# A graph convolution stage with another layout of its late units, other buffer counts and another order of work

**Profile.** The page is one execution under the profiler, slowest core; times in us unless marked ns, Lnnn a source line. Parts: engine busy times, 40 slices in busy tenths (PEclk is TensorE's granted clock), DMA queues, the critical chain, the costliest instruction groups (busy, mean ns, idle before and its releaser), DMA issues. The chain is left out here.

```text
span 1461.4 us, 18651 instructions; the slowest of 8 cores (1454.9 to 1461.4 us)
## 1 busy us (share of the span) xinstructions
PE 1249.8 (86%) x6597; PEld 901.2 (62%) x6597; DVE 1020.7 (70%) x2032; ACT 643.5 (44%) x1050; POOL 334.5 (23%) x332
## 2 busy tenths in 40 slices
PE   3689888898699983986899999989699999999973
PEld 1255555556556662864899999966455554655543
DVE  2766676665669935455999999655668867788733
ACT  3355444444333312332977777726323344423432
POOL 0000000000000070543333222110023556435541
PEclk9789999999799965897999999999679999999985
DMA  8999988820400000001999999510000000000000
GB/s 273 303 323 319 321 286 290 296 101 22 144 1 0 1 1 1 1 19 27 186 211 176 166 170 182 104 55 1 10 1 1 1 1 1 1 2 1 1 1 12
DMA packets 44187, 146.54 MB, mean 100 GB/s; under 512 B 8377, under 2 KB 18904, under 8 KB 40769
## 3 DMA queue, kind: packets, MB, share of 16 engines
q1 hardware_dynamic: 30993, 101.06, 21.1%
q0 software_dynamic: 13104, 44.31, 16.4%
HBM read 144.93 MB, written 0.43 MB: 99 GB/s over the span
## 5 line engine op out<-in xcount | busy, mean ns | idle before, releaser
L1516 PE MATMUL ga_acc<-h_hi,ga_e_lo 128*128 128x258 f32 (+1 forms) x676 | 194.4, 288 | 7.8 <-DVE ga_e_lo L1447 6.2
L2313 POOL TENSOR_TENSOR X<-X 128x624 f32<-128x624 f32 (+12 forms) x124 | 161.2, 1300 | 170.4 <-ACT X L2462 169.5
L1518 PE MATMUL ga_acc<-h_hi,ga_e_hi 128*128 128x258 f32 (+1 forms) x676 | 192.0, 284 | 0.0
L1517 PE MATMUL ga_acc<-h_lo,ga_e_hi 128*128 128x258 f32 (+1 forms) x676 | 191.8, 284 | 0.0
L403 PE MATMUL gc_acc<-gc_cols,gc_xs 128*128 128x512 f32 x312 | 147.8, 626 | 32.7 <-DVE gc_xs L498 23.4
L2462 ACT ACTIVATE X<-at_psR 128x832 f32<-128x832 f32 (+6 forms) x132 | 97.5, 738 | 144.4 <-PE at_psR L2404 71.5
L1516 PEld LDWEIGHTS ga_acc<-h_hi,ga_e_lo 128*128 128x128 f32 (+1 forms) x676 | 128.5, 190 | 10.6 <-DVE ga_e_lo L1447 7.5
L1517 PEld LDWEIGHTS ga_acc<-h_lo,ga_e_hi 128*128 128x128 f32 (+1 forms) x676 | 128.7, 190 | 0.0
L1518 PEld LDWEIGHTS ga_acc<-h_hi,ga_e_hi 128*128 128x128 f32 (+1 forms) x676 | 128.3, 190 | 0.0
L403 PEld LDWEIGHTS gc_acc<-gc_cols,gc_xs 128*128 128x128 f32 x312 | 62.0, 201 | 105.1 <-issue 92.9
L1436 DVE SCALAR_TENSOR_TENSOR ga_ring<-ga_ab,f 128x512 f32<-128x512 f32 (+1 forms) x182 | 120.7, 707 | 3.2 <-ACT ga_ab L1379 3.2
(11 more groups left out here) (363 smaller groups left out, 2534.9 us busy)
## 6 DMA issues: line engine op xcount, KB each, us to landing
gc_rows<-in_adj SPq DMA_DIRECT2D x26, 1664.0 KB, 10.6
ga_ring<-in_adj_blocks POOLq DMA_DIRECT2D x78, 512.0 KB, 8.0
gc_cols<-in_adjT SPq DMA_DIRECT2D x26, 768.0 KB, 13.0
gc_raw<-in_adj_blocks SPq DMA_DIRECT2D x39, 512.0 KB, 6.1
gc_raw<-in_adj_tail SPq DMA_DIRECT2D x13, 256.0 KB, 5.1
ga_ring<-in_adj_tail POOLq DMA_DIRECT2D x13, 256.0 KB, 5.6
hy_win<-in_in_wT SPq DMA_DIRECT2D x1, 2336.0 KB
X<-in_x SPq DMA_DIRECT2D x1, 1408.0 KB
```

What stands on the lines that cost most here:

```text
L1516: pe.matmul(to, lo, h_hi[0:r, 2 * k + j, :], start=(k + j == 0), stop=False)
L1517: pe.matmul(to, hi, h_lo[0:r, 2 * k + j, :], start=False, stop=False)
L1518: ins = pe.matmul(to, hi, h_hi[0:r, 2 * k + j, :], start=False, stop=last)
L2313: eng.tensor_tensor(to, to, got, ALU.add).then_inc(done, 1)
```

**Timings so far.**

| what | before |
|---|---|
| time, median of 3 runs (range) | 1482.57 us (1467.1 to 1483.53) |
| profiled execution: time / span of its slowest core | 1463.57 us / 1461.4 us |
| TensorE / VectorE / ScalarE busy, whole span | 1249.8 / 1020.7 / 643.5 us |
| first work of the next stage on GpSimd (the convolution has ended) | 378.0 us |
| moved by DMA in the first 380 us | 92.61 MB |
| adj by rows, one load per tile | 26 x 1664 KB |
| adj transposed, early columns | 26 x 768 KB |
| late units, full blocks / tail blocks, one load per pair of tiles | 39 x 512 KB / 13 x 256 KB |
| one half of a row maximum on VectorE (L510) | 1879 ns, 52 of them |
| queue of the loads: waits for a raw buffer / for a row buffer | 199.7 us in 24 waits / 42.3 us in 22 waits |

**Computes.**

```python
def _L0_gnn_ref(x, adj, W, b):
    D = jnp.sum(adj, axis=1)
    d_inv_sqrt = jnp.power(D + 1e-09, -0.5)
    adj_norm = adj * d_inv_sqrt[:, None] * d_inv_sqrt[None, :]
    h = adj_norm @ x
    out = h @ W.T + b
    return jax.nn.relu(out)
...
x = x + _L0_gnn_ref(_layernorm(x, axis=-1), adj, L0_gnn_W, L0_gnn_b)
```

**Change tried.** Late units are laid out in a new input so that each partition's part of a unit is one run (8 KB for a full one) and one load; the raw ring has three places instead of two, the ring of early columns three instead of four. Tokens are loaded in four pieces instead of three, two of them within the loop. On ScalarE and VectorE both halves of a unit come ahead of the row sums and row maxima, and in the tail VectorE takes a finished unit and its tokens before it prepares the unit after next.

```diff
@@ -171,18 +171,19 @@
            (26, range(15, 18)), (27, range(18, NT))]
 
 
-def stage_gcn(nc, X, mv1, amax, ident, x_in, adj, adjT, adj_blocks, adj_tail, wT, bias):
-
-
-    ROWS, COLS, RAW, HALF, XS, XR = 3, 4, 2, 2, 4, 10
-    PIECES = [(0, 4), (4, 14), (14, NT - 1)]
-    STATS_IN = [range(0, 1), range(1, 4), range(4, 9), range(9, 14), range(14, 20), range(20, NT)]
+def stage_gcn(nc, X, mv1, amax, ident, x_in, adj, adjT, adj_late, wT, bias):
+
+
+    ROWS, COLS, RAW, HALF, XS, XR = 3, 3, 3, 2, 4, 10
+    PIECES = [(0, 2), (2, 6), (6, 14), (14, NT - 1)]
+    STATS_IN = [range(0, 1), range(1, 2), range(2, 4), range(4, 6), range(6, 10), range(10, 14), range(14, 18),
+                range(18, 22), range(22, NT)]
     LAST_UNIT = len(GCN_UNITS)
     with ExitStack() as ctx:
         m = Mem(nc, ctx)
         rows = m.sb("gc_rows", [P, ROWS, NP])
         cols = m.sb("gc_cols", [P, COLS, WIDE_EARLY])
-        raw = m.sb("gc_raw", [P, RAW, 4, BLK])
+        raw = m.sb("gc_raw", [P, RAW, 4 * BLK])
         u_hi = m.sb("gc_u_hi", [P, HALF, 4, BLK], F32R)
         u_lo = m.sb("gc_u_lo", [P, HALF, 4, BLK], F32R)
         xs = m.sb("gc_xs", [P, XS, DM])
@@ -228,6 +229,11 @@
             tiles = GCN_CHUNKS[GCN_UNITS[n][0]]
             return [slice(0, tiles // 2), slice(tiles // 2, tiles)]
 
+        def unit_of(ring, n):
+
+            g, b = GCN_UNITS[n]
+            return ring[:, 0:GCN_CHUNKS[g] * GCN_LATE[b][1]].rearrange("p (j i) -> p j i", j=GCN_CHUNKS[g])
+
         def units_before_chunk(g):
             return 4 * g
 
@@ -250,19 +256,17 @@
 
                     if t >= COLS:
                         sp.wait_ge(tile_used, t - COLS + 1)
-                    sp.dma_start(cols[:, t % COLS, :], adjT[t * P:(t + 1) * P, 0:WIDE_EARLY]
+                    sp.dma_start(cols[:, t % COLS, :], adjT[t * P:(t + 1) * P, :]
                                  ).then_inc(cols_loaded[t % COLS], 16)
 
                 def load_unit(n):
 
                     g, b = GCN_UNITS[n]
-                    k0, k1, w = GCN_FIRST[g] // 2, GCN_FIRST[g + 1] // 2, GCN_LATE[b][1]
-                    src = adj_blocks[3 + b, k0:k1] if b < 3 else adj_tail[k0:k1]
+                    j, w = GCN_CHUNKS[g], GCN_LATE[b][1]
+                    at = GCN_FIRST[g] * LATE_COLS + j * GCN_LATE[b][0]
                     if n >= RAW:
                         sp.wait_ge(u_lo_ready, 2 * (n - RAW + 1))
-                    for k in range(k1 - k0):
-                        ins = sp.dma_start(raw[:, n % RAW, 2 * k:2 * k + 2, 0:w], src[k]
-                                           ).then_inc(raw_loaded[n % RAW], 16)
+                    sp.dma_start(raw[:, n % RAW, 0:j * w], adj_late[:, at:at + j * w]).then_inc(raw_loaded[n % RAW], 16)
 
                 load_x(0)
                 load_rows(0)
@@ -271,15 +275,16 @@
                 load_x(1)
                 load_cols(1)
                 load_rows(2)
-                load_x(2)
-                sp.wait_ge(x_zero, 1)
-                sp.dma_start(X[0:LAST, NT - 1, :], x_in[(NT - 1) * P:N, :]).then_inc(x_loaded[2], 16)
                 load_cols(2)
                 for s in range(NT):
                     if s + 3 < NT:
                         load_rows(s + 3)
-                    if s + 3 < NT:
                         load_cols(s + 3)
+                    if s < 2:
+                        load_x(s + 2)
+                    if s == 1:
+                        sp.wait_ge(x_zero, 1)
+                        sp.dma_start(X[0:LAST, NT - 1, :], x_in[(NT - 1) * P:N, :]).then_inc(x_loaded[3], 16)
                     if s == 8:
                         sp.dma_start(w_sb[:, :, :], wT.rearrange("(c p) o -> p c o", p=P)).then_inc(w_loaded, 16)
                         sp.dma_start(b_sb[:, :], row_on_all(bias)).then_inc(w_loaded, 16)
@@ -321,13 +326,12 @@
                 def unit_high(n, half):
 
                     w = GCN_LATE[GCN_UNITS[n][1]][1]
-                    pairs = [GCN_CHUNKS[GCN_UNITS[v][0]] // 2 for v in range(n % RAW, n + 1, RAW)]
                     if half == 0:
-                        act.wait_ge(raw_loaded[n % RAW], 16 * sum(pairs))
+                        act.wait_ge(raw_loaded[n % RAW], 16 * (n // RAW + 1))
                         if n >= HALF:
                             act.wait_ge(unit_full, 2 * (n - HALF + 1))
                     js = halves(n)[half]
-                    act.activation(u_hi[:, n % HALF, js, 0:w], raw[:, n % RAW, js, 0:w],
+                    act.activation(u_hi[:, n % HALF, js, 0:w], unit_of(raw[:, n % RAW, :], n)[:, js, :],
                                    ACT.Copy).then_inc(u_hi_ready, 1)
 
                 def evacuate(b):
@@ -367,18 +371,18 @@
                         square_root(s + 2)
                     if 0 <= n:
                         unit_high(n, 0)
-                    if 1 <= n <= 4:
-                        take_first(n - 1)
-                    if s + 3 < NT:
-                        row_sum(s + 3)
-                    if 0 <= n:
                         unit_high(n, 1)
                     if s + 2 < NT:
                         tokens_high(s + 2)
-                act.wait_ge(max_ready, 2 * NT)
+                    if s + 3 < NT:
+                        row_sum(s + 3)
+                    if 1 <= n <= 4:
+                        take_first(n - 1)
+                act.wait_ge(deg_ready, NT)
                 act.activation(dsq[:, :], deg[:, :], ACT.Sqrt).then_inc(dsq_ready, 1)
                 for half in range(2):
                     unit_high(22, half)
+                act.wait_ge(max_ready, 2 * NT)
                 for b in range(3):
                     evacuate(b)
                 for n, tokens in GCN_END:
@@ -472,8 +476,8 @@
                     if not tiles:
                         return
                     last = tiles[-1]
-                    dve.wait_ge(x_loaded[[last < b for a, b in PIECES].index(True) if last < NT - 1 else 2],
-                                32 if last >= PIECES[2][0] else 16)
+                    dve.wait_ge(x_loaded[[last < b for a, b in PIECES].index(True) if last < NT - 1 else 3],
+                                32 if last >= PIECES[3][0] else 16)
                     for t in tiles:
                         ins = dve.bn_stats(stats[:, t, :], X[:, t, :])
                     link(ins)
@@ -515,7 +519,7 @@
                     dve.wait_ge(u_hi_ready, 2 * n + half + 1)
                     if n >= HALF:
                         dve.wait_ge(unit_full, 2 * (n - HALF + 1))
-                    dve.tensor_tensor(u_lo[:, n % HALF, js, 0:w], raw[:, n % RAW, js, 0:w], u_hi[:, n % HALF, js, 0:w].bitcast(F32),
+                    dve.tensor_tensor(u_lo[:, n % HALF, js, 0:w], unit_of(raw[:, n % RAW, :], n)[:, js, :], u_hi[:, n % HALF, js, 0:w].bitcast(F32),
                                       ALU.subtract).then_inc(u_lo_ready, 1)
 
                 def take(n):
@@ -553,6 +557,7 @@
                 row_max(1, 0)
                 tokens_low(1)
                 row_max(1, 1)
+                statistics(STATS_IN[2])
                 for s in range(NT - 1):
                     n = s - 3
                     if n >= 5:
@@ -561,16 +566,14 @@
                         degree(s + 2)
                     if s + 2 < NT:
                         scaled(s + 2)
-                    if s + 2 < len(STATS_IN):
-                        statistics(STATS_IN[s + 2])
+                    if s + 3 < len(STATS_IN):
+                        statistics(STATS_IN[s + 3])
                     if n >= 0:
                         unit_low(n, 0)
+                        unit_low(n, 1)
                     if s + 2 < NT:
                         row_max(s + 2, 0)
                         tokens_low(s + 2)
-                    if n >= 0:
-                        unit_low(n, 1)
-                    if s + 2 < NT:
                         row_max(s + 2, 1)
                 dve.wait_ge(max_ready, 2 * NT)
                 dve.tensor_tensor(amax[:, :], top2[:, 0, :], top2[:, 1, :], ALU.max)
@@ -581,12 +584,12 @@
                 dve.wait_ge(dinv_ready, 1)
                 dve.wait_ge(w_loaded, 32)
                 for n, tokens in GCN_END:
+                    take(n)
+                    for t in tokens:
+                        token(t)
                     if 23 <= n + 2 < LAST_UNIT:
                         for half in range(2):
                             unit_low(n + 2, half)
-                    take(n)
-                    for t in tokens:
-                        token(t)
                 token(NT)
                 dve.wait_ge(x_summed, 2 * NT)
                 link(dve.tensor_scalar(mv1[:, :, 0], total[:, :], 1.0 / DM, None, ALU.mult))
@@ -2610,8 +2613,8 @@
         stored = m.sem("stored")
         mv = m.sb("mv", [P, NT, 2])
         amax = m.sb("amax", [P, NT])
-        stage_gcn(nc, X, mv, amax, ident, io["x"], io["adj"], io["adjT"], io["adj_blocks"],
-                  io["adj_tail"], io["gcn_wT"], io["gcn_b"])
```

(8 more changed lines are left out.)

**Outcome.** The kernel now needs 3.3% less time.

The changed kernel took 1432.27 us (median; 1424.05 us the fastest) against 1483.05 us for the kernel before in the same session (1467.1 us the fastest); the ratio is 0.9665, 95% interval 0.9563 to 0.9767. The profiled executions have spans of 1461.4 and 1421.9 us. So it is faster by more than was forecast, and just outside the range, on the fast side. (The two medians are over all four executions of each kernel; the ratio leaves out one disturbed execution on each side.)

A forecast was written before the change was run, and what follows sets the result against it. The prediction took TensorE's waits to bound the graph convolution, then the transfers once those went. It took 20 us (steady part) plus 5 us (tail) off 1482.6 us, giving 1457 us, range 1437 to 1475.

The forecast's parts named there:

- That TensorE waited for the unit's second low half, and that the new order ends this: Graph convolution loops: TensorE waits 1.4 us a step for the low half; preparing both halves about 4 us earlier removes it.
- What held the second half back: Graph convolution loops: VectorE reaches it only after one 1.88 us maximum and the tokens' low parts, waiting 1.8 us for ScalarE.
- The transfers then become the limit; of the 1.4 us about 1.0 us a step stays: Graph convolution, steady part: steps go from 11.5 us towards 10.2 us at full DMA share, saving 20 us over 20 steps.
- About 5 us in the tail: Tail of the graph convolution: VectorE taking accumulators out first and preparing later gives back about 5 us.
- The places: Load queue: a third raw place lets it run ahead; three column places instead of four take some of that back.
- its way to a slower time: Load queue: column loads waiting for TensorE hold rows and units; 2 us a step exposed gives about 1515 us; slower: chance 0.03.
- The longer runs: Loads of units: longer runs valued at nothing, since total bytes count in all steps and are unchanged.
- The base: Whole kernel: the starting time of 1482.6 us, from which the forecast took 25 us.

**Why the prediction was wrong about the size.**

The prediction said 1457 us, 1437 to 1475 us; measured were 1432.27 us. The main cause of the outcome is the order of work inside the loops: with that order alone the kernel before went from 1465.98 to 1437.14 us (ratio 0.9793, interval 0.9698 to 0.9888), and its steady part (first unit matmul to last early matmul) from 241.8 to 216.2 us. The order in the tail gives the rest: putting it back alone lengthened the tail from 46.7 to 60.1 us.

The forecast took 25 us off: 20 us in the steady part and 5 us in the tail. The traces show 38.3 us in the stage: 24.8 us in the steady part, 11.9 us in the tail, 1.6 us at the start. The tail was thus the larger miss. Even so, 38.3 us off the 1482.6 us that the forecast started from would be 1444 us, inside the range; the rest of the 50.8 us between the two medians is in neither trace and goes with the spread of the executions (see the base, below).

- **That TensorE waited for the unit's second low half, and that the new order ends this: right.** The wait was 23.5 us over 17 steps before and has gone. With the loop order put back alone it returned as 24.8 us over 17, and the steady part went from 217.0 to 245.7 us. The second half should come about 4 us sooner; counted from the start of the early matmuls it comes 3.2 us sooner, at 4.7 instead of 7.9 us, and TensorE needs it at 6.5 us.
- **What held the second half back: right in the names, not in the weights.** The prediction gave the maximum of 1.88 us and the wait for ScalarE together. With VectorE's order changed alone the steady part was still 239.0 us, of 241.8 us before; with ScalarE's alone it fell to 219.6 us. So the main cause was the row sum of 3.15 us, which ScalarE did ahead of both the second half and the tokens' high part; which of these two mattered is not separated. The Trainium skill, on the page "PSUM — Partial Sum Buffer", section "Engine vs sequencer instructions", says that the queues of ScalarE and VectorE are strictly first in, first out. The traces agree: with VectorE's order alone it stood 2.68 us with a maximum ready to run.
- **"The transfers then become the limit; of the 1.4 us about 1.0 us a step stays": this step failed.** The prediction put the floor of a step at 10.2 us, from 3.4 MB at 333 GB/s. A step fell to 9.98 us, which is TensorE's own work without gaps (three steps of 10.64 us and one of 8.01 us). The transfers were not what held it there: with the places put back, a step at a DMA share of 0.30, when the loads had run out, took the same 10.63 us, and after the change TensorE had no gap from 96 to 290 us. They were close to it, as a full share moved 341 GB/s, with which 3.4 MB take 10.0 us. The share of 0.85 to 0.95 before was the effect of TensorE's pace: with the loop order put back alone it fell to 0.87 to 0.92 again in three of four windows of 40 us. The sum was also not worked out by its own floor: from 11.5 to 10.2 us are 1.3 us a step, of which it took 1.0. And it counted 20 steps. The saving was 1.5 us a step in 16 steps, so the gain a step was too small and the number of steps too large, and it is luck that the forecast of 20 us came as near to 24.8 us as it did.
- **"About 5 us in the tail": the mechanism was right, the term mis-sized.** It gave 11.9 us. The profile showed 9.2 us of TensorE's waits for a place to project into, and all of them go, not half; matmuls behind those gaps also ran at a lower granted clock (0.83 and 0.84 in two windows of 10 us with the old tail order, 1.00 without). The third raw place is not behind it: with three places and the old tail order the tail was 60.1 us.
- **The places: no gain and no harm.** The prediction let the third raw place help and the lost column place take some back, and its way to a slower time (1515 us) was the one queue waiting for columns; that sum is 2 us in each of 26 steps less the 20 us, and leaves the 5 us of the tail out. The queue does wait there now, 131.1 us in 18 waits instead of 199.7 us in 24 for raw places, and with the places put back alone the steady part is 218.2 against 217.0 us, with equal steps. The Trainium skill, "Perfetto Trace Analysis", section "Optimization Strategy", says that a gap which repeats can mean that there are too few buffers. Here the gap repeated in every step, and no place was lacking: it came from the order.
- **The longer runs: valued at nothing, and so it was.** In 120 to 280 us the queue moved 48.29 MB at a share of 89.4% before, 53.73 MB at 98.6% after: 338 and 341 GB/s for a full share. The Trainium skill, "DMA: Bandwidth & Descriptors", section "Rules for kernel authors", asks for 1 MiB or more in one DMA for the highest bandwidth; the units went from 512 to 1024 KB, and the kernel with 512 KB loads and the loop order has the same steady part (216.2 us). In this queue, which also carries loads of 768 and 1664 KB, no gain from it is shown.
- **A cost that the prediction did not name.** The new order also puts ScalarE's taking of the first units' results behind the row sum. In the first step where that matters TensorE stood for 3.58 us, and its granted clock was 0.66 from 90 to 95 us; the step took 16.07 us against 10.86 us before.
- **The start.** The first unit matmul comes 1.6 us sooner on the slowest core. With the new pieces of tokens that mark lies at 72.7 to 74.9 us, with the old ones at 71.8 to 75.4 us; no effect of the pieces is shown.
- **The base.** The sum was taken off the median of 1482.6 us of three executions (1467.1 to 1483.53 us), while the trace that gave its terms is of an execution of 1463.57 us. In the session of the experiments the same kernel's median over 13 executions was 1465.98 us. The traces save 2.7% (1461.4 to 1421.9 us); the ratio of 0.9665 has this in its interval, but its centre is not to be explained by the stage alone.

**What to carry to other kernels.**

Where two engines prepare one unit for a third in halves, a long instruction that nobody waits for should not stand between the halves on either engine. Look first at the engine at the head of the chain: here the edit on the second engine alone left the time where it was. When an engine repeats the same gap in every step, follow one period backwards through all engines before counting buffers. And when two resources are both near full, compare each one's own period with the other's, since a share below one may be only the effect of the other's pace. The trace before held TensorE's: two of its steps, begun at 98.44 and 109.31 us, had no gap and took 10.87 and 8.02 us, where the steps of the same sizes that followed took 12.40 and 9.06 us. Last, when an instruction is moved behind a long one, ask who waits for it in the first steps as well.

**What the runs showed that was not expected.**

- The share of the DMA engines is a poor witness here: in windows of 10 us TensorE was busy throughout at a share of 1.00 and 334 GB/s as well as at 0.52 and 179 GB/s, where the loads ran out.
- In the kernel before, TensorE's shown wait was 1.48 us in a full step, but such a step took 12.40 us (early matmuls begun at 128.84 and 141.24 us) against 10.64 us, 1.76 us more: the marked wait is less than the whole loss.
- An f32 matmul of 128x512 shows as two records of 0.44 us (12 in 5.31 us), f32r ones of 128x512 begin 0.23 us apart; so the three f32r passes (about 0.7 us) of a late column block cost TensorE less than the one in f32 (0.88 us).
